# A stencil layer and a two-way Mamba layer on one core: centre and first stack of the pointwise product as float16 pairs, the depthwise chain's second half in PSUM, tile loads in three parts

## The chip, the cores and the metric

The kernel runs on one core of a Trainium2 chip. The metric is device time in microseconds (us) of one execution, the median of three. It was 6567.02 us before the change (6566.49 to 6568.94).

## What is computed

The input x is 8 x 128 x 128 x 128 (batch, channel, row, column), float32. Two layers follow one another.

```python
s = nnstacking(x)                        # 5 shifted copies: 640 channels
y = conv1(s) + conv2(s, dilation 8) + conv3(s, dilation 12)   # all depthwise
x = conv4(y) + x                         # 640 -> 128 channels, 1x1
o = silu(dw3x3(lin1(x)))                 # 1x1, then depthwise 3x3
s = fc_in(o)                             # 128 -> 32, tokens = rows x columns
y1, y2 = mamba2(s), flip(mamba2(flip(s)))
o = batchnorm(fc_out(y1 + y2))
x = sigmoid(conv4_(o)) * x + x
```

The Mamba block has an inner width of 64, a state of 64 and ends in a root-mean-square norm over 64 values (with 1e-5 added to the mean square).

## The kernel before

**Phase A** (128 channels, one after the other). TensorE convolves one channel of all batches with banded matrices, in three float16 products of high and low parts. Four of the five stacks go to DRAM through `ya` and `st_d`, the fifth (the centre stack) through `y4` and `s4_d`. ScalarE evicts two rows of four and the centre stack (`evict`, L758 and L762) and splits inputs (L747, L749); VectorE evicts the others (L974), prepares taps (`centre_taps`, L952 to L957) and splits (L964, L966). SyncE issues every DMA in order: for each channel `load_channel` (L474, L479) of the channel after next, then `store_channel` (L486, L491, L494). GpSimd does nothing.

**Phase B** (8 batches of 32 tiles of 128 x 512). `run` writes one order by hand for all engines: `step(t, g)` handles tile t of the current batch's convolution work and group g of the batch before it for the Mamba work. The first batch has no g (steps of t alone), the next seven have both, then comes a part with g alone (the tail), which also multiplies finished tiles and takes statistics of them (`past`). Every batch ends in steps with t alone and a serial piece `after` (`pre` on VectorE). A tile's convolution work is spread over steps: `pointwise` (step t+1), `lin` (t+2), `borders` and `begin_block_conv` (t+3), `block_conv`, silu, `fc`, `rest_of_s` (t+4).

- TensorE: `exponents` (L1396 to L1398), `carried` (L1431), `inputs` (L1361 to L1370), `pointwise` part 0 (L1313 centre, L1314 first stack), `pairs` (L1377, L1386), `pointwise` part 1 (L1316 second stack, L1318 to L1321 third and fourth, each as a product of 508 columns and one of the 4 columns that wrap), `chunk_states` (L1409), `lin` (L1329), `turned` (L1455), `products` (L1421), `fc` (L1338). Products of float32 are two instructions each in the trace.
- VectorE: `carried_part` (L1128), five taps of the 3x3 chain (L1033, j = 2 to 6), `norm` (L1140 sum, L1142 adds the constant), `scaled_x` (L1096), j = 7, `scaled_b` (L1100), `mixes` (L1106), j = 8 and the last sum (L1038), `take_conv` (L1010), `states` (eight of L1116), `sums` (two of L1122), `rest_of_s` (L1044).
- ScalarE: `decays` (table load and exponential, L834), `inputs` (table load L819, L819, L821), `squares` (L839), L826, L829, `smooth` (L806), `take_lin` (L780), `take_y` (L844), `late` (L813), `borders` (L788, L789), `begin_block_conv` (L798, j = 0 and 1), then the next step's `decays`.
- GpSimd: `gated` (L698, L701), `params` (L680 to L684), `normed` (L706 power, L708), `spread` (two of L692), `correct` (L669, L672).
- SyncE: `load_s4` of group g+2 (L530), then a wait for `x1_done` of tile t-1, its store (L545), the seven loads of tile t+1 (`load_y`, L517 to L522), `store_y` (L535, L536), the s stores (L557).

The 3x3 chain has two accumulators, `chain = [bank[6][:], wk([P, T])]`: even taps go to a PSUM bank, odd ones to SBUF. The PSUM bank `misc_bank` holds the result of `lin` until L780 and that of `fc` until L1044.

**Phase C** multiplies again, gates and writes the output. The change doesn't touch it.

Of the kernel before, what the change touches and what calls it, by code (L numbers as in the profile page):

```python
# [5 lines left out]
F32 = mybir.dt.float32  # L6
# [35 lines left out]
WSCALE = 1024.0  # L42

# [64 lines left out]
def program(nc, a):  # L108
    with ExitStack() as ctx:
# [85 lines left out]
        cbias = sb("cbias", [P, 1])  # L195
        half = sb("minus_half", [P, M * 2])
# [49 lines left out]
        ed = [wk([P, B, NE]) for k in range(2)]  # L246

# [3 lines left out]
        yt = [arena[:, 18 * T + k * 7 * T:18 * T + k * 7 * T + 5 * T].rearrange("p (s t) -> p s t", t=T) for k in range(2)]  # L251
        xt = [arena[:, 18 * T + k * 7 * T + 5 * T:18 * T + k * 7 * T + 6 * T] for k in range(2)]
# [6 lines left out]
        chain = [bank[6][:], wk([P, T])]  # L259
# [76 lines left out]
        yfix_done = sem("yfix_done")  # L336
        conv_done = sem("conv_done")
        x1_done = sem("x1_done")
# [106 lines left out]
        def _(sp):  # L445
# [42 lines left out]
            def store_rest(ch):  # L488
# [3 lines left out]
                sp.wait_ge(out_act, ch.count(7))  # L492
                sp.sem_inc(passed, 1)
                sp.dma_start(s4_c[ch.c], y4[ch.slot].rearrange("p b w -> p (b w)")).then_inc(ya_stored[ch.slot], 16)  # L494
# [18 lines left out]

            def load_y(n):

                for s, to, fr in ((0, 0, W), (1, W, 0)):
                    sp.dma_start(yt[n.slot][:, s, to:to + 3 * W], st_t[n.b, :, s, n.i, fr:fr + 3 * W]).then_inc(y_loaded[n.slot], 16)  # L517
                for s, to, fr in ((0, 3 * W, 0), (1, 0, 3 * W)):
                    sp.dma_start(yt[n.slot][:, s, to:to + W], st_t[n.b, :, s, n.i, fr:fr + W]).then_inc(y_loaded[n.slot], 16)
                sp.dma_start(yt[n.slot][:, 2:4, :], st_t[n.b, :, 2:4, n.i, :]).then_inc(y_loaded[n.slot], 16)  # L520
                sp.dma_start(yt[n.slot][:, 4, :].rearrange("p (r w) -> p r w", w=W), s4_t[n.b, :, :, n.i, :]).then_inc(y_loaded[n.slot], 16)
                sp.dma_start(xt[n.slot], x_d[n.b, :, bass.ds(n.i * T, T)]).then_inc(y_loaded[n.slot], 16)  # L522
# [15 lines left out]
            def step(t, g):  # L538
                if g and not (g.known and g.c > NT - 3):
                    load_s4(g.back(-2))  # L540
                u = t and t.on(1)
                if u:
# [3 lines left out]
                if t and (not t.known or t.c < NT):  # L546
                    load_y(t.next(1))
# [28 lines left out]
            def lead_in(t):  # L576
                load_y(t)

# [54 lines left out]
        def _(pool):  # L633
# [19 lines left out]
            pool.tensor_copy(ident_h[:], ident[:]).then_inc(prep, 1)  # L653
# [57 lines left out]
            def step(t, g):  # L711
# [14 lines left out]
                if n:  # L726
                    correct(n)
# [884 lines left out]
```

## Time and profile before

| what | value |
|---|---|
| median of three runs | 6567.02 us |
| profiled execution | 6578.6 us, span 6576.9 us |
| phase A | 27 to 1406 us |
| phase B, first batch | 1406 to 1830 us |
| phase B, seven batches with both parts | 1830 to 5587 us |
| tail | 5587 to 6054 us |
| phase C with its start | 6054 to 6577 us |
| TensorE, VectorE, ScalarE, GpSimd busy | 88%, 70%, 54%, 36% |
| mean granted TensorE clock | 0.936 of full speed |

Times of instructions are from one profiled execution, which took 11.6 us more than the median. Busy time tells how full an engine is; the waits and the chain of work tell which one the others wait for. A line number stands for every instruction that it issues.

### The profile page before, as it was taken

How to read it: one execution, taken by the hardware profiler on the slowest of the kernel's cores; microseconds unless marked ns; L12 is line 12 of the kernel's file. 1: busy time of each engine (PE TensorE's matmuls, PEld its weight loads, DVE VectorE, ACT ScalarE, POOL GpSimd, SP SyncE). 2: the span in 40 equal slices, each digit the busy share in tenths (PEclk: the TensorE clock that was granted, in tenths of full speed). 3: DMA queues.
4: the chain of work that ended last, by engine and by line, in shares of the span. 5: the costliest groups of instructions: out<-in, count | busy, mean ns of one | idle time of the engine just before them, and what ended most of it. 6: DMA issues, size and time to landing. Idle time of an engine off the chain costs nothing.

```text
span 6576.9 us, 242737 instructions
## 1 busy us (share of the span) xinstructions
PE 5765.0 (88%) x89252; PEld 3189.0 (48%) x89252; DVE 4580.8 (70%) x8970; ACT 3554.8 (54%) x5626; POOL 2384.6 (36%) x3353
## 2 busy tenths in 40 slices
PE   8999999976679969969969988996996997998666
PEld 4444444432246646646646655664664664554222
DVE  4555555535569969969978986996996997776433
ACT  4555555533256646646656655664664664443555
POOL 0000000000046636636646655664663663554000
PEclk9999999988789989989989998998998998999888
DMA  7999999977646646646646655664664664665999
GB/s 281 334 334 335 332 336 336 333 262 167 154 140 184 181 123 183 187 120 188 184 122 183 183 160 145 186 185 125 184 184 120 183 182 144 183 181 166 388 426 411
DMA packets 851837, 1435.81 MB, mean 218 GB/s; under 512 B 106384, under 2 KB 550640, under 8 KB 792944
## 3 DMA queue, kind: packets, MB, share of 16 engines
q1 hardware_dynamic: 851440, 1430.90, 68.3%
q8 instruction: 203, 3.33, 0.2%
q14 instruction: 194, 1.59, 0.1%
HBM read 865.37 MB, written 565.19 MB: 218 GB/s over the span
## 4 chain that ended last, share of the span: by engine, by line
PE 33%; DVE 17%; issue 9%; DMA 9%; ACT 8%; DVEq 1%; SPq 1%; POOL 1%; ACTq 0%; POOLq 0%
DVE arena L1116 4%; PE bank L1370 4%; DMA result<-arena 3%; PE bank L1361 3%; DMA arena<-in_x 3%; PE bank L1316 2%; PE bank L1313 2%; PE bank L1421 2%; PE bank L1320 2%; PE bank L1314 2%; DMA arena<-y_spill 2%; PE bank L1329 2%; PE bank L1318 2%; ACT L834 2%; DVE bank L1033 2%
## 5 line engine op out<-in xcount | busy, mean ns | idle before, releaser
L1262 PE MATMUL bank<-arena 32*128 32x512 f16 x15360 | 880.1, 375 | 19.8 <-DVE arena L966 10.3
L1033 DVE SCALAR_TENSOR_TENSOR bank<-arena,dww,bank 128x512 f32<-128x512 f32 x1024 | 763.2, 745 | 35.1 <-ACT bank L798 35.1
L806 ACT ACTIVATE arena<-arena,dwb 128x512 f32<-128x512 f32 x256 | 184.9, 722 | 1101.9 <-DVE arena L1038 1101.9
L1033 DVE SCALAR_TENSOR_TENSOR arena<-arena,dww 128x512 f32<-128x512 f32 x768 | 772.3, 1006 | 0.0
L974 DVE TENSOR_SCALAR arena<-bank 128x512 f32<-128x512 f32 x512 | 329.7, 686 | 635.3 <-PE bank L1262 635.3
L706 POOL TENSOR_TENSOR rs<-ssq,minus_half 128x8 f32<-128x8 f32 x256 | 518.8, 2026 | 435.9 <-DVE ssq L1142 431.6
L698 POOL TENSOR_TENSOR arena<-arena 128x512 f32<-128x512 f32 x256 | 324.1, 1266 | 934.5 <-DVE arena L1128 934.5
L1262 PEld LDWEIGHTS bank<-arena 32*128 32x128 f16 x15360 | 371.4, 91 | 516.1 <-issue 107.8
L1116 DVE SCALAR_TENSOR_TENSOR arena<-arena,bank 128x64 f32<-128x64 f32 x2048 | 572.5, 280 | 68.4 <-PE bank L1409 3.6
L758 ACT ACTIVATE arena<-bank 128x512 f32<-128x512 f32 x512 | 276.5, 592 | 525.8 <-PE bank L1262 525.8
L658 POOL MEMSET arena<- 128x780 f32 x2 | 1.5, 747 | 1403.6 <-SPq L511 1403.6
L1275 PE MATMUL bank<-arena 32*32 32x512 f16 x15360 | 468.6, 375 | 0.0
L1361 PE MATMUL bank<-arena,wbc_h 128*64 128x512 f16 x3072 | 435.3, 394 | 18.9 <-DVE arena L1128 1.6
L1536 PE MATMUL bank<-arena,wfin 128*128 128x512 f32 x512 | 315.7, 775 | 153.6 <-DMA arena<-y_spill 145.8
L701 POOL TENSOR_TENSOR arena<-arena 128x512 f32<-128x512 f32 x256 | 392.0, 1531 | 20.1
L1370 PE MATMUL bank<-wtok_h,arena 128*128 128x128 f16 x6144 | 389.3, 220 | 0.0
L1219 DVE SCALAR_TENSOR_TENSOR arena<-arena 128x512 f32<-128x512 f32 x256 | 172.5, 690 | 297.8 <-ACT arena L893 163.9
L1313 PE MATMUL bank<-arena,w 128*128 128x512 f32 x512 | 294.5, 658 | 97.4 <-DMA arena<-in_x 96.4
L1370 PEld LDWEIGHTS bank<-wtok_h,arena 128*128 128x128 f16 x6144 | 345.5, 98 | 55.1 <-issue 55.1
L1338 PE MATMUL bank<-arena,fcdt 128*48 128x256 f32 x1024 | 180.2, 430 | 213.5 <-ACT arena L806 200.3
L834 ACT ACT_TABLE_LOAD x248 | 318.2, 1283 | 56.2 <-PE bank L1398 39.9
L819 ACT ACT_TABLE_LOAD x256 | 328.4, 1283 | 4.6
(226 smaller groups left out, 12330.7 us busy)
## 6 DMA issues: line engine op xcount, KB each, us to landing
stack_spill<-arena SPq DMA_DIRECT2D x256, 1024.0 KB, 4.0
arena<-stack_spill SPq DMA_DIRECT2D x257, 512.0 KB
arena<-s_spill SPq DMA_DIRECT2D x1024, 128.0 KB
arena<-stack_spill SPq DMA_DIRECT2D x514, 192.0 KB
arena<-y_spill SPq DMA_DIRECT2D x72, 1024.0 KB, 9.7
arena<-center_spill SPq DMA_DIRECT2D x257, 256.0 KB
arena<-in_x SPq DMA_DIRECT2D x257, 256.0 KB
arena<-in_x_planes SPq DMA_DIRECT2D x128, 512.0 KB, 6.0
```

What stands on the lines that cost most here:

```text
L701: pool.tensor_tensor(yz[:], ysum[:], zs[:], ALU.mult).then_inc(yz_done, 1)
L706: pool.tensor_tensor(rs[:], ssq[:], half[:], ALU.pow).then_inc(rs_done, 1)
L819: act.activation(Bs[:], pb[0][:], ACT.Silu, bias=cbB[:, 0:1], scale=1.0 / WSCALE).then_inc(bs_done, 1)
L834: act.activation(Lm.rearrange("p d m t -> p (d m t)"), ex_bank[:], ACT.Exp).then_inc(l_done, 1)
L974: dve.tensor_scalar(ya[ch.slot][:, hb * HB:(hb + 1) * HB, r, :], bank[r][:].rearrange("p (b w) -> p b w", w=W), 1.0 / WSCALE, None, ALU.mu ...
L1033: dve.scalar_tensor_tensor(rows(acc_odd) if j == 7 else sum_j, block_source(u, j), dww[:, j:j + 1], sum_j, ALU.mult, ALU.add).then_inc(dw_ ...
L1116: dve.scalar_tensor_tensor(dst, own[:, k, :], pd[g.slot][:, k:k + 1], pb[2 + k % 2][:, o:o + DI], ALU.mult, ALU.add).then_inc(h_done, 1)
L1262: ins = mm(bank[r][:], tw[g, j * TG:j * TG + 4 * MB], xx[g, bs, XB + COFF[j]:XB + COFF[j] + W], start=n == 0, stop=n == len(work) - 1)
L1275: ins = mm(bank[4 + hb][q * MB:(q + 1) * MB, :], tw[g, j * TG + 4 * MB:(j + 1) * TG], xx[g, hb * HB:(hb + 1) * HB, XB + COFF[j]:XB + COFF[ ...
L1313: mm(out, w4[:, 4, :], y[:, 4], start=True, stop=False)
L1361: ins = mm(pb[k][dir_rows(d), :], wbc_h[:, hw, d, k * DS:(k + 1) * DS], s4[g.slot][d][:, hs_, :], start=n == 0, stop=n == 2)
L1370: ins = mm(pb[2 + m // 2][:, o:o + P], s4[g.slot][d][:, hs_, m * P:(m + 1) * P], wtok_h[:, hw, d, :], start=False, stop=m % 2 + d == 2 and ...
```

## The change

1. `chain` becomes `[bank[6][:], misc_bank[:]]`: odd taps accumulate in the PSUM bank that `lin` and `fc` use. ScalarE waits for `sl_done` (L1044 of the same step) before j = 1; TensorE's `lin` waits for j = 7.
2. Centre and first stack are multiplied as float16 pairs: three products of one pass each in place of one float32 product. The centre stack is split in phase A by GpSimd and stored as pairs; the first stack is split in each step, its high part by ScalarE at the end of the step, its low part by GpSimd after `correct`. Results of phase A are scaled by 0.25 and the weights by 4.
3. Second, third and fourth stack: one float32 product of 512 columns each; the loads put the shifted stacks one word off.
4. Loads of a tile are issued in three parts: first stack and centre after `first_done` (TensorE's first-stack products of the tile two before), the others after `conv_done`, x after `x1_done`. There are seven as before, with the same sizes; those of the first and second stack stay parted in rows of three and one.
5. The norm's constant moves from VectorE (L1142) to GpSimd.

```diff
-        chain = [bank[6][:], wk([P, T])]
+        y0h = wk([P, 2, T], F16)
+        chain = [bank[6][:], misc_bank[:]]
 # SyncE, store_rest
-                sp.wait_ge(out_act, ch.count(7))
+                sp.wait_ge(y4_split, ch.count(2))
 # SyncE, step
+                n = t.next(1) if t and (not t.known or t.c < NT) else None
+                if n:
+                    if u:
+                        sp.wait_ge(first_done, u.count())
+                        sp.sem_inc(passed, 1)
+                    load_first(n)
+                    if u:
+                        sp.wait_ge(conv_done, u.count())
+                        sp.sem_inc(passed, 1)
+                    load_y(n)
                 if u:
                     sp.wait_ge(x1_done, u.count())
...
-                if t and (not t.known or t.c < NT):
-                    load_y(t.next(1))
+                if n:
+                    load_x(n)
 # GpSimd, phase A
+            def split_center(ch):
+                pool.wait_ge(ya_stored[ch.slot], ch.back(2).dma(4))
...
+                pool.wait_ge(out_act, ch.count(7))
...
+                pool.tensor_copy(y4p[ch.slot][:, :, 0, :], y4[ch.slot]).then_inc(y4_split, 1)
+                pool.wait_ge(y4_split, ch.count(2, 1))
...
+                pool.tensor_tensor(y4p[ch.slot][:, :, 1, :], y4[ch.slot], y4p[ch.slot][:, :, 0, :], ALU.subtract).then_inc(y4_split, 1)
 # GpSimd, steps: after correct(n)
+            def first_stack(n):
+                pool.wait_ge(y0_split, n.count(2, 1))
+                pool.tensor_tensor(y0h[:, 1, :], yt[n.slot][:, 0, :], y0h[:, 0, :], ALU.subtract).then_inc(y0_split, 1)
 # GpSimd, normed
-                pool.tensor_tensor(rs[:], ssq[:], half[:], ALU.pow).then_inc(rs_done, 1)
-                pool.wait_ge(rs_done, g.count())
+                pool.tensor_tensor(rs[:], ssq[:], eps[:], ALU.add).then_inc(rs_done, 1)
+                pool.wait_ge(rs_done, g.count(2, 1))
+                pool.tensor_tensor(rs[:], rs[:], half[:], ALU.pow).then_inc(rs_done, 1)
+                pool.wait_ge(rs_done, g.count(2))
 # ScalarE, phase A evict: one more wait, y4_split of the channel two before
 # ScalarE, begin_block_conv
                     for j in range(2):
+                        if j == 1:
+                            act.wait_ge(sl_done, t.at(4).count())
 # ScalarE, at the end of step, after begin_block_conv(t)
+            def first_stack(n):
+                act.wait_ge(y_loaded[n.slot], n.dma(7))
+                act.wait_ge(first_done, n.back(1).count())
+                act.activation(y0h[:, 0, :], yt[n.slot][:, 0, :], ACT.Copy).then_inc(y0_split, 1)
 # VectorE, norm
-                dve.wait_ge(sum_done, g.count(2, 1))
-                dve.tensor_scalar(ssq[:], ssq[:], DI * 1e-5, None, ALU.add).then_inc(sum_done, 1)
 # TensorE, pointwise
-                        mm(out, w4[:, 4, :], y[:, 4], start=True, stop=False)
-                        mm(out, w4[:, 0, :], y[:, 0], start=False, stop=False)
+                        for n, (hw, hs_) in enumerate(((0, 0), (0, 1), (1, 0))):
+                            mm(out.rearrange("p (r w) -> p r w", w=W), w4c_h[:, hw, :], yc[u.slot][:, :, hs_, :], start=n == 0, stop=False)
+                        pe.wait_ge(y0_split, u.count(2))
+                        for hw, hs_ in ((0, 0), (0, 1), (1, 0)):
+                            ins = mm(out, w40_h[:, hw, :], y0h[:, hs_, :], start=False, stop=False)
+                        ins.then_inc(first_done, 1)
                     else:
                         mm(out, w4[:, 1, :], y[:, 1], start=False, stop=False)
                         pe.wait_ge(yfix_done, u.count(4))
-                        mm(out[:, :, 0:W - 1], w4[:, 2, :], y[:, 2, :, 1:W], start=False, stop=False)
-                        mm(out[:, :, W - 1:W], w4[:, 2, :], y[:, 2, :, 0:1], start=False, stop=False)
-                        mm(out[:, :, 1:W], w4[:, 3, :], y[:, 3, :, 0:W - 1], start=False, stop=False)
-                        mm(out[:, :, 0:1], w4[:, 3, :], y[:, 3, :, W - 1:W], start=False, stop=True).then_inc(conv_done, 1)
+                        mm(out, w4[:, 2, :], yr[u.slot][:, 1:T + 1], start=False, stop=False)
+                        mm(out, w4[:, 3, :], yl[u.slot][:, 0:T], start=False, stop=True).then_inc(conv_done, 1)
 # TensorE, lin
+                    pe.wait_ge(dw_chain, t.at(4).count(8, 6))
```

## Rows read from the trace of the kernel before

**Rows 1.** Windows: us, busy PE, PEld, DVE, ACT, POOL, clock, DMA share, GB/s
```profile
200.00:1400.00 1200.00, 1191.71 (x32240) 557.16 (x32236) 626.07 (x1339) 635.21 (x1006) 0.00 (x0) 1.00 0.91 333
...
1560.00:1780.00 220.00, 147.52 (x376) 63.11 (x376) 124.29 (x190) 65.50 (x132) 15.12 (x76) 0.81 0.71 165
...
3000.00:3200.00 200.00, 197.64 (x2719) 121.58 (x2718) 184.41 (x353) 131.20 (x216) 127.55 (x180) 1.00 0.68 188
```
**Rows 2.** L1128, one a step, in 2440 to 2860 us: first and last start
```profile
L1128 DVE TENSOR_TENSOR arena<-bank,arena x28: 678/690/692, 2448.7 to 2846.8; 128x512 f32<-128x512 f32 x28
```
**Rows 3.** The chain of work: start, us, engine, what it writes, line
```profile
2712.23 0.59 PE bank L1338 x4
...
2729.26 0.70 DVE arena L1128
```
**Rows 4.** ScalarE in order of time, end of one step and start of the next
```profile
2714.40 0.71 ACT L798 ACTIVATE arena<-arena,dww 128x512 f32<-128x512 f32 x1
2715.13 1.28 ACT L834 ACT_TABLE_LOAD   x1
...
2719.49 0.63 ACT L839 ACTIVATE arena<-arena 128x512 f32<-128x512 f32 x1
...
2728.82 0.71 ACT L798 ACTIVATE arena<-arena,dww 128x512 f32<-128x512 f32 x1
```
**Rows 5.** VectorE in order of time, from the norm to the step's end
```profile
2720.15 0.69 DVE L1140 TENSOR_REDUCE ssq<-arena 128x8 f32<-128x512 f32 x1 [0.97 <-ACT arena L839]
...
2721.22 0.69 DVE L1096 TENSOR_TENSOR arena<-arena 128x512 f32<-128x512 f32 x1 [0.18 <-issue]
...
2728.92 0.41 DVE L1044 TENSOR_TENSOR arena<-bank,arena 112x256 f16<-112x256 f32 x1
```
**Rows 6.** TensorE: pointwise and what follows it; float16 products of phase A
```profile
2717.44 1.08 PE L1313 MATMUL bank<-arena,w 128*128 128x512 f32 x2
...
2719.21 0.60 PE L1377 MATMUL bank<-ident,arena 128*128 128x128 f32 x4
...
2720.37 1.12 PE L1316 MATMUL bank<-arena,w 128*128 128x512 f32 x2
...
2723.48 0.69 PE L1409 MATMUL bank<-arena 64*64 64x64 f32 x32
...
803.34 3.43 PE L1262 MATMUL bank<-arena 32*128 32x512 f16 x60 [0.17 <-issue]
```
**Rows 7.** Groups of instructions in 2440 to 2860 us
```profile
L1033 DVE SCALAR_TENSOR_TENSOR arena<-arena,dww 128x512 f32<-128x512 f32 x85 | 91.0, 1070 | 0.0
L1033 DVE SCALAR_TENSOR_TENSOR bank<-arena,dww,bank 128x512 f32<-128x512 f32 x114 | 84.8, 744 | 0.7 <-ACT bank L798 0.7
...
L701 POOL TENSOR_TENSOR arena<-arena 128x512 f32<-128x512 f32 x28 | 44.8, 1600 | 2.2
...
L698 POOL TENSOR_TENSOR arena<-arena 128x512 f32<-128x512 f32 x28 | 35.5, 1267 | 93.0 <-DVE arena L1128 93.0
```
**Rows 8.** SyncE's own waits in 2500 to 2800 us: total, times, longest
```profile
SPq L544 <- DVE arena L1010: 37.2, 21, 2.8
```
**Rows 9.** First batch: L1010, one a step, and TensorE's wait for a load
```profile
L1010 DVE SCALAR_TENSOR_TENSOR arena<-bank,cbias,arena x32: 744/750/751, 1434.4 to 1792.8; 128x512 f32<-128x512 f32 x32
...
1645.78 2.07 PE L1313 MATMUL bank<-arena,w 128*128 128x512 f32 x2 [5.31 <-DMA arena<-in_x]
```
**Rows 10.** Phase A in order of time
```profile
803.21 1.83 ACT L762 ACTIVATE arena<-bank 128x512 f32<-128x512 f32 x3 [0.90 <-PE bank L1275]
...
805.28 0.33 SPq L494 DMA_DIRECT2D center_spill<-arena  x1
...
807.08 0.76 SPq L479 DMA_DIRECT2D arena<-in_traw  x1
...
813.47 0.15 DVE L952 TENSOR_TENSOR mid_w<-arena 128x5 f32<-128x5 f32 x1
...
816.88 0.85 ACT L749 ACTIVATE arena<-arena 128x800 f16<-128x800 f32 x1
```

More of the change, by code:

```diff
@@ L42 @@
 WSCALE = 1024.0
+YSCALE = 0.25
+GAP = 2
 CREDIT = 128
@@ L512, in _, with load_first, load_x @@
             sp.dma_start(edges[:].rearrange("p r n k -> p (r n k)"), e_d).then_inc(edges_loaded, 16)
+            def load_first(n):
+                sp.dma_start(yt[n.slot][:, 0, 0:T - W], st_t[n.b, :, 0, n.i, W:T]).then_inc(y_loaded[n.slot], 16)
+                sp.dma_start(yt[n.slot][:, 0, T - W:T], st_t[n.b, :, 0, n.i, 0:W]).then_inc(y_loaded[n.slot], 16)
+                sp.dma_start(ycw[n.slot], s4_t[n.b, :, :, n.i, :]).then_inc(y_loaded[n.slot], 16)
             def load_y(n):
[L516 to L521, printed above, removed]
+                sp.dma_start(yt[n.slot][:, 1, W:T], st_t[n.b, :, 1, n.i, 0:T - W]).then_inc(y_loaded[n.slot], 16)
+                sp.dma_start(yt[n.slot][:, 1, 0:W], st_t[n.b, :, 1, n.i, T - W:T]).then_inc(y_loaded[n.slot], 16)
+                sp.dma_start(yrl[n.slot], st_t[n.b, :, 2:4, n.i, :]).then_inc(y_loaded[n.slot], 16)
+            def load_x(n):
                 sp.dma_start(xt[n.slot], x_d[n.b, :, bass.ds(n.i * T, T)]).then_inc(y_loaded[n.slot], 16)
@@ L576, in lead_in @@
             def lead_in(t):
+                load_first(t)
                 load_y(t)
+                load_x(t)
             def load_past(g):
@@ L653, in _ @@
             pool.tensor_copy(ident_h[:], ident[:]).then_inc(prep, 1)
+            pool.memset(eps[:], DI * 1e-5).then_inc(prep, 1)
+            pool.wait_ge(prep, 18)
             pool.wait_ge(ready, 1)
+            def split_center(ch):
+                pool.wait_ge(ya_stored[ch.slot], ch.back(2).dma(4))
+                pool.sem_inc(passed, 1)
+                pool.wait_ge(out_act, ch.count(7))
+                pool.sem_inc(passed, 1)
+                pool.tensor_copy(y4p[ch.slot][:, :, 0, :], y4[ch.slot]).then_inc(y4_split, 1)
+                pool.wait_ge(y4_split, ch.count(2, 1))
+                pool.sem_inc(passed, 1)
+                pool.tensor_tensor(y4p[ch.slot][:, :, 1, :], y4[ch.slot], y4p[ch.slot][:, :, 0, :], ALU.subtract).then_inc(y4_split, 1)
+            with pool.Fori(0, C // 2) as v:
+                for k in range(2):
+                    split_center(Chan(v, k))
             pool.wait_ge(a_end, 1)
@@ L758, in evict @@
                         act.activation(ya[ch.slot][:, bs, r, :], bank[r][:].rearrange("p (b w) -> p b w", w=W), ACT.Copy,
[L759 removed]
+                                       scale=YSCALE / WSCALE).then_inc(out_act, 1)
                 act.wait_ge(rows_done, ch.count())
+                act.wait_ge(y4_split, ch.back(2).count(2))
                 for hb, to, fr in ((0, slice(0, P), slice(0, P)), (1, slice(0, DS), slice(DS, P)), (1, slice(DS, P), slice(0, DS))):
                     act.activation(y4[ch.slot][to, hb * HB:(hb + 1) * HB, :], bank[4 + hb][fr, :].rearrange("p (b w) -> p b w", w=W),
[L763 removed]
+                                   ACT.Copy, scale=YSCALE / WSCALE).then_inc(out_act, 1)
             split(Chan(0, 0))
@@ L837, in squares @@
                 act.wait_ge(yz_done, g.count())
-                act.wait_ge(sum_done, g.back(1).count(2))
+                act.wait_ge(sum_done, g.back(1).count())
                 act.activation(ysq[:], yz[:], ACT.Square).then_inc(ysq_done, 1)
@@ L864, in step @@
                     begin_block_conv(t)
+                if t and (not t.known or t.c < NT):
+                    first_stack(t)
             def after(b):
@@ L937, in _ @@
                 link(dve.tensor_tensor(w_h[:, 1], w[:], w_h[:, 0], ALU.subtract))
-            dve.wait_ge(aprep, 1)
+            dve.wait_ge(aprep, 2)
+            link(dve.tensor_scalar(w4[:], w4[:], 1.0 / YSCALE, None, ALU.mult))
+            for w_h, k in ((w4c_h, 4), (w40_h, 0)):
+                link(dve.tensor_copy(w_h[:, 0], w4[:, k, :]))
+                link(dve.tensor_tensor(w_h[:, 1], w4[:, k, :], w_h[:, 0], ALU.subtract))
             link(dve.tensor_scalar(nega[:], nega[:], -1.0, None, ALU.mult))
```

44 lines of the change are left out of this document (29 added, 15 removed).

## The prediction, made before the changed kernel was run

> **What bounds the kernel now.** I read the windows first. Phase A is TensorE's: busy 1191.7 of 1200 us [rows 1]. In the seven batches with both parts TensorE is busy 197.6 and VectorE 184.4 of 200 us [rows 1], and one step takes (2846.8 - 2448.7) / 27 = 14.74 us [rows 2]. Two engines that full say little about which one the others wait for, so the chain of work comes next. It isn't one engine's list: it runs along TensorE to `fc` (L1338) at 2712.23, over ScalarE, into VectorE, and back to TensorE after L1128 at 2729.26 [rows 3]. It passes once through each engine in two steps. The timelines of its parts show two stretches without a gap. From the last chain start of ScalarE (L798, j = 1, 2714.40) over two table loads to the norm on VectorE (2720.15) are 5.75 us [rows 4, 5]. From the norm to the end of L1044 (2728.92 + 0.41) are 9.18 us, all VectorE [rows 5]. Together 14.93 us, already about the length of a step. The one thing that keeps them from being a ring is that j = 1 does not wait for L1044: the next one starts at 2728.82, 0.5 us before L1044 has ended [rows 4, 5]. The first batch, without Mamba work, is set by loads: TensorE stands 5.31 us for one [rows 9], the clock is at 0.81 and tiles come every (1792.8 - 1434.4) / 31 = 11.56 us [rows 1, 9].
>
> **The steps with both parts.** The change closes that ring. j = 1 now writes the bank that L1044 reads, so ScalarE waits for L1044, and only then come j = 1, the new copy of the first stack, `decays`, `inputs` and `squares`, for which the next norm waits. The new ring, term by term:
> - norm to the end of L1044: 9.18 us [rows 5]. L1142 goes. L1096 starts 1.07 us after the norm now [rows 5]; behind one another such operations start about 0.62 apart (the norm lasts 0.69), so -0.45: 8.73.
> - L1044's end to j = 1: between 0.03 us (from L839's end, 2719.49 + 0.63, to the norm) and 0.18 (L1096 after its wait for L1142) [rows 4, 5]; I take 0.14, since this handover too goes to another engine that stands ready.
> - j = 1 to the norm: 5.75, plus the copy. The float32 copies of this size take 0.63 to 0.71 [rows 4]; behind one another they start some 0.1 sooner than that. +0.58: 6.33.
>
> Sum 15.2 us against 14.74: **+0.46 a step**. It holds where there are both a group and a chain, steps 4 to 31 of seven batches: 28 x 7 x 0.46 = +90 us. Bounds: 15.0 (copy and handover at their cheapest) gives +50, 15.5 gives +147. VectorE gets to the norm early in this ring: after L1044 it has L1128 and five taps, about 0.6 + 5 x 0.66 = 3.9 us of the 6.5, so it stands some 2.5 us before each norm.
>
> GpSimd runs beside ScalarE's part. After the copy (j = 1 + 1.3 us) it subtracts, then does L698 and L701 for L839, on which ScalarE squares. A two-input operation of this size takes 1.27 (L698) to 1.60 (L701) [rows 7]: 1.3 + 0.1 + 1.27 + 1.35 + 1.6 = 5.6 us after j = 1, and ScalarE itself arrives there after 5.09 + 0.58 = 5.7 [rows 4]. A tie; with 1.60 for each it is 6.2 and the step 15.6 to 15.7, which is the heavy side of the range. Behind GpSimd's new wait are queued L698 and L701 alone; its other work follows the norm and has 2 us to spare.
>
> TensorE: part 0 takes 2719.21 - 2717.44 = 1.77 us [rows 6]. Float16 products of 512 columns run four side by side in phase A, 60 in 3.43 us, so one takes 4 x 3.43 / 60 = 0.23 [rows 6]; six are 1.37, -0.40. Part 1 takes 2723.48 - 2720.37 = 3.11 [rows 6] and becomes three products of 1.77 / 2 = 0.88, 2.65: -0.46. In all -0.9 us a step, and in the ring it buys nothing: TensorE is not in it. Its wait for the first stack's low part costs nothing either: that is ready 2.7 us after j = 1, and part 0 asks for it 3.8 us after (L1128, L1361 to L1370 and the three centre products lie between). The wait of `lin` for j = 7 is covered too: L1100, for which L1409 waits, is behind j = 7 on VectorE.
>
> VectorE's taps: those with the sum in SBUF take 1070 ns in the mean, those in the bank 744 [rows 7]. Three a step: about 1.0 us a step less. It falls into the 2.5 us that VectorE stands, so I count nothing; if that cover were gone it would be up to 1.0 us a step. The Trainium skill (GPSIMD Engine Reference, "1. Specifications") says that GpSimd's SBUF interfaces are shared with VectorE and contended by VectorE instructions with two SBUF inputs. The trace agrees: the slow ones are those with two SBUF inputs. By that rule alone the change would gain 1.0 us a step, 200 us; it is the mechanism of the first rival.
>
> Steps 1 to 3 of a batch have no chain yet and are TensorE's: -0.9 x 3 x 7 = **-19**. The tail has 32 steps in which VectorE's norm is followed by L1096 as here; -0.45 at most, but the constant now lengthens GpSimd's way to the power by about as much: **-5** (0 to -14).
>
> SyncE issues sixteen DMAs a step in order, as before. Now it stands 37.2 / 21 = 1.8 us a step for `x1_done` [rows 8], so its own work is some 12.9 of the 14.74. Its two new waits stand ahead of `x1_done`, and behind them are queued the x1 store, `load_x`, `store_y`, the s stores and the next `load_s4`. The three parts are issued in the order in which TensorE and VectorE free them (part 0, part 1, L1010), so only the last wait ends late; between L1010 and the next part 0 are some 8 us of the 15.2, and 10 of the DMAs, at 0.8 us each, just fit. The loads are for a tile whose products start more than a step later. Cost 0; if a store or `load_s4` came 1 us late, the buffers, loaded two groups ahead, would still cover it.
>
> **The first batch.** The loads of the first part leave earlier, which shortens TensorE's wait for them. Against it stands a new way through the step's end: j = 1, copy, subtraction, three products, part 1, `lin`, L780, `fc`, L813, j = 1, by my count 1.3 + 1.4 + 0.69 + 2.65 + 4.1 = 10.1 us; the last term is `lin` 0.88, L780 with its handovers 1.1, and 2.17 from `fc` to j = 1 (2714.40 - 2712.23 [rows 3, 4]). In it TensorE stands 3.6 us before the first stack. The granted clock already averages 0.81 in this stretch [rows 1], and after a wait of 5.31 us two instructions of L1313 take 2.07 instead of 1.08 us [rows 6, 9]; if it falls here as well the way is 12.5. So between (10.1 - 11.56) x 31 = -45 and (12.5 - 11.56) x 31 = +29; I take **0**.
>
> **Phase A.** GpSimd's split (copy and subtraction of 1024 columns) comes between the end of L762 (805.04) and the centre store, and the taps' load for a later channel is queued behind that store on SyncE. From 805.04 until those taps are wanted (L749 at 816.88) are 11.8 us. Used are 0.24 to the store, 1.80 to L479, the load (issued 807.08, wanted by L952 at 813.47: 6.4 at most) and 0.9 for the taps [rows 10]: 9.3. The split by twice L698's and L701's time is 2.5 to 3.2 for the subtraction; the copy has one input and lies between 1.0 and that. I take 1.3 + 2.5 = 3.8, 1.3 over the room, or 0.65 a channel, since the loop spans two. But a later issue finds a shorter queue (DMA share 0.91 [rows 1]), which should give most of it back: **+10**, bounds 0 and 128 x 0.65 = +83. The last channel's split and a few set-up operations: **+4**. The Trainium skill (GPSIMD Engine Reference, "4.1 Engine selection") has two-input operations at about half VectorE's speed and one-input ones near its rate. By it the copy is the cheap one, as I took it; no row shows such a copy.
>
> **Sum.** 90 - 19 - 5 + 0 + 10 + 4 = +80 on the profiled execution's 6578.6 us: 6659. That execution is 11.6 above the median, so the forecast is **6647 us**.
>
> **Rivals.**
> - *The ring does not bind (faster).* If VectorE's stretch to L1044 ends before ScalarE is ready for j = 1, the two-step chain of rows 3 stays: -0.9 on TensorE, -0.45 on VectorE, +0.58 on ScalarE, in two steps, -0.4 a step: -78 + 10 + 4 - 19 - 5 = -88, 6479 us. It decides from a stretch of 8.2 us instead of 8.7. For it: both engines' work shrinks by 1 us. Against it: the stretch is solid VectorE work.
> - *The ring at its cheapest, loads at their best.* +50 - 45 - 19 - 5 + 4 = -15: 6552 us, and 6543 with the tail at its best. For it: the split loads aim at the one stretch that waits for loads.
> - *Heavy.* GpSimd slower than ScalarE in the ring (15.5, +147) and phase A over its room (+40): 147 + 40 - 19 - 5 + 4 = +167, 6734 us. For it: L701's 1600 ns beside VectorE's work. Against it: the taps that slow it leave SBUF.
> - *The bank move does nothing for VectorE:* its taps stay at 1070 ns. In the ring that is hidden and the forecast stands.
>
> **Chances.** Forecast 0.50, heavy 0.20, ring not binding 0.15, cheapest 0.15. The range holds all but the faster rival: 6543 to 6734. What can be told from no change is 0.2%, 13 us. Slower by more: heavy, and nearly all of the forecast's, 0.68. Faster: 0.15 and half of the cheapest, 0.22. Within: 0.10.
>
> **What would show it.** Right: L1128 every 15.2 us; j = 1 starts within 0.2 us after L1044's end; VectorE idle 2 to 3 us before L1140, released by L839; TensorE with gaps in each step at a clock of 1.00; L1033 at 745 ns throughout. Wrong: steps of 14.3 or less with VectorE or TensorE full; j = 1 well after L1044; a phase A longer than 1410 us by more than 50, with TensorE waiting for ScalarE or VectorE; L839 released by GpSimd's L701 by more than 0.3 us, which would be the heavy case.

## The result and the profile after

The changed kernel takes **6697.1 us** (median of four runs, 6687.9 to 6703.3) against 6568.0 for the kernel before on the same chip: ratio 1.0195, 95% interval 1.0177 to 1.0212. The forecast was 6647. The profiled execution took 6699.7 us, span 6697.9, clock 0.936, against 6578.6 for the one before: the two profiled executions are 121 us apart.

The stages first, each from the start of one instruction to the start of another:

| stage | before | after | difference | forecast |
|---|---|---|---|---|
| phase A, to the last eviction of the centre stack | 1405.0 | 1468.3 | +63.3 | +10 |
| first batch, first to last L1010 (now L1085) | 358.5 | 363.0 | +4.5 | 0 |
| seven batches with both parts | 3724.0 | 3778.8 | +54.8 | +71 (90 - 19) |
| tail | 487.7 | 488.0 | +0.3 | -5 |
| the rest (gaps, phase C) | 601.7 | 599.8 | -1.9 | +4 |

So the steps did what was expected, and phase A lost as much again.

The windows of the changed kernel, columns as in [rows 1]:

```profile
200.00:1400.00 1200.00, 1147.40 (x30768) 533.24 (x30764) 750.88 (x1281) 608.92 (x960) 342.46 (x214) 0.99 0.87 319
1560.00:1780.00 220.00, 145.49 (x337) 55.07 (x336) 119.36 (x182) 74.45 (x147) 32.64 (x94) 0.79 0.61 160
3000.00:3200.00 200.00, 187.40 (x2700) 111.49 (x2697) 148.92 (x307) 130.50 (x209) 132.20 (x201) 0.99 0.69 180
```

In the steps VectorE fell from 184.4 to 148.9 busy of 200 us and TensorE from 197.6 to 187.4, and yet a step is longer. Both have room now; the time is in a ring that neither fills. In phase A TensorE, full before, stands for 53 us of 1200.

**The ring.** ScalarE's timeline of the changed kernel, one step, from the second chain start (j = 1) to the squares:

```profile
2675.91 0.69 ACT L861 ACTIVATE bank<-arena,dww 128x512 f32<-128x512 f32 x1
2676.98 0.69 ACT L861 ACTIVATE bank<-arena,dww 128x512 f32<-128x512 f32 x1 [0.37 <-DVE arena L1119]
2677.61 0.61 ACT L875 ACTIVATE arena<-arena 128x512 f16<-128x512 f32 x1
2678.24 1.28 ACT L903 ACT_TABLE_LOAD   x1
...
2682.60 0.63 ACT L908 ACTIVATE arena<-arena 128x512 f32<-128x512 f32 x1
```

VectorE's timeline of the same step, norm (L1215, was L1140), `scaled_x` (L1171, was L1096), remainder (L1119, was L1044) and the next norm:

```profile
2668.11 0.69 DVE L1215 TENSOR_REDUCE ssq<-arena 128x8 f32<-128x512 f32 x1 [2.41 <-ACT arena L908]
2668.82 0.69 DVE L1171 TENSOR_TENSOR arena<-arena 128x512 f32<-128x512 f32 x1
...
2676.52 0.42 DVE L1119 TENSOR_TENSOR arena<-bank,arena 112x256 f16<-112x256 f32 x1
2676.86 0.68 DVE L1203 TENSOR_TENSOR arena<-bank,arena 128x512 f32<-128x512 f32 x1
2677.45 3.38 DVE L1108 SCALAR_TENSOR_TENSOR bank<-arena,dww,bank 128x512 f32<-128x512 f32 x5
2683.26 0.69 DVE L1215 TENSOR_REDUCE ssq<-arena 128x8 f32<-128x512 f32 x1 [2.42 <-ACT arena L908]
```

Read it around: norm 2668.11 to the end of L1119 at 2676.94 is 8.83 us; from there to j = 1 are 0.04; from j = 1 to the next norm 6.28. Sum 15.15, and norm to norm is 15.15. The ring is closed by the two bracketed waits: ScalarE's for L1119 and VectorE's 2.42 us for the squares. j = 1 no longer starts before the remainder has ended, as it did in [rows 4, 5]. The five taps are one row of 3.38 us now, with no tap of 1070 ns [rows 7].

GpSimd's timeline of that stretch (subtraction, then the two products that the squares wait for):

```profile
2678.30 1.16 POOL L729 TENSOR_TENSOR arena<-arena 128x512 f16<-128x512 f32 x1 [3.29 <-ACT arena L875]
2679.41 1.28 POOL L755 TENSOR_TENSOR arena<-arena 128x512 f32<-128x512 f32 x1
2680.77 1.27 POOL L758 TENSOR_TENSOR arena<-arena 128x512 f32<-128x512 f32 x1
```

It is done at 2682.04, 0.56 us ahead of the squares. The tie was decided for ScalarE, because the product that took 1600 ns beside taps in SBUF [rows 7] takes 1.27 beside taps in the bank.

**Phase A.** The waits in 200 to 1400 us (total, times, longest), first SyncE's own queue at the centre store in the kernel before:

```profile
SPq L493 <- ACT arena L762: 140.6, 112, 1.7
```

The same wait in the changed kernel:

```profile
SPq L509 <- POOL arena L700: 467.7, 107, 4.9
```

The waits of the engines in the same stretch:

```profile
DVE mid_w L1027 <- DMA arena<-in_traw: 190.7, 93, 3.0
...
ACT arena L809 <- DVE arena L1032: 67.6, 58, 2.7
...
PE bank L1335 <- ACT arena L818: 43.9, 23, 2.2
```

SyncE stands 4.4 us a channel for GpSimd's subtraction (L700), where it stood 1.3 for L762, with the loads of the next channel behind it. VectorE's first operation on a new channel's taps then stands 1.8 us a channel for their load. TensorE loses its 43.9 us in 23 places only. The loss isn't even: from one start of L1027 to the next, 134 to 1447 us, 28 channels of 117 take over 11.6 us (up to 13.3) and the others about 10.8. One of the long ones in the timeline, first VectorE:

```profile
644.09 0.17 DVE L1027 TENSOR_TENSOR mid_w<-arena 128x5 f32<-128x5 f32 x1 [2.54 <-DMA arena<-in_traw]
644.29 1.06 DVE L1029 TENSOR_TENSOR mid_t<-mid_mask,mid_w 128x160 f32<-128x160 f32 x1
645.39 2.28 DVE L1032 TENSOR_TENSOR arena<-arena,mid_t 128x160 f32<-128x160 f32 x1
```

GpSimd's split of the centre stack beside it:

```profile
644.14 1.04 POOL L697 CAST arena<-arena 128x1024 f16<-128x1024 f32 x1 [7.18 <-ACT arena L823]
645.36 2.13 POOL L700 TENSOR_TENSOR arena<-arena 128x1024 f16<-128x1024 f32 x1 [0.18 <-POOL arena L697]
```

ScalarE, which needs L1032:

```profile
647.71 0.87 ACT L809 ACTIVATE arena<-arena 128x800 f16<-128x800 f32 x1 [2.65 <-DVE arena L1032]
```

And TensorE, which needs ScalarE:

```profile
649.60 3.43 PE L1335 MATMUL bank<-arena 32*128 32x512 f16 x60 [2.12 <-ACT arena L818]
```

Two small operations of 160 columns, 0.33 us each where nothing disturbs them, take 1.06 and 2.28 us: each ends 0.17 to 0.18 us after the GpSimd operation that runs beside it (645.18 and 647.49). The late load has pushed them under the cast and the subtraction. ScalarE's split waits for them, TensorE for ScalarE. In this channel they cost 2.7 us more than undisturbed, and TensorE stood 2.12: lateness without the disturbance might have cost it nothing. No kernel here has late taps with GpSimd idle, so that stays open.

**The first batch.** Waits in 1560 to 1780 us:

```profile
POOL arena L729 <- ACT arena L875: 123.9, 18, 7.6
...
PEld bank L1389 <- POOL arena L729: 67.7, 18, 3.8
...
PE bank L1389 <- POOL arena L729: 58.8, 18, 3.3
```

TensorE stands 58.8 / 18 = 3.3 us a step before the first stack's products, for the subtraction of GpSimd. The wait for a load [rows 9] has been exchanged for this one, and the batch is as long as it was.

### The profile page after: what moved, and what is told of

Its sections match the earlier page's. It is cut to its first block, busy times and chain, and to the rows that moved or that the text cites. A ratio compares the mean times of both kernels' runs of the same rounds, so it can differ in the third digit from the quotient of the medians.

```text
span 6697.9 us, 245197 instructions
## 1 busy us (share of the span) xinstructions
PE 5674.0 (85%) x88740; PEld 3010.8 (45%) x88740; DVE 4502.9 (67%) x8719; ACT 3706.7 (55%) x5882; POOL 2978.1 (44%) x4122
## 4 chain that ended last, share of the span: by engine, by line
DVE 17%; PE 16%; issue 15%; ACT 13%; DMA 8%; POOL 5%; DVEq 2%; ACTq 1%; SPq 1%; POOLq 0%
DVE arena L1191 5%; DMA result<-arena 4%; PE bank L1524 3%; ACT L888 3%; ACT L903 3%; DVE bank L1108 2%; DVE arena L1108 2%; DMA arena<-y_spill 2%; ACT arena L888 2%; DMA arena<-in_x 1%; ACT arena L908 1%; PE bank L1445 1%; DVE arena L1175 1%; DVE arena L1181 1%; PE bank L1436 1%
## 5 line engine op out<-in xcount | busy, mean ns | idle before, releaser
L1108 DVE SCALAR_TENSOR_TENSOR bank<-arena,dww,bank 128x512 f32<-128x512 f32 x1536 | 1058.0, 751 | 35.0 <-ACT bank L861 35.0
L869 ACT ACTIVATE arena<-arena,dwb 128x512 f32<-128x512 f32 x256 | 184.8, 722 | 1009.0 <-DVE arena L1113 1009.0
L729 POOL TENSOR_TENSOR arena<-arena 128x512 f16<-128x512 f32 x256 | 296.1, 1156 | 915.7 <-ACT arena L875 915.0
L697 POOL CAST arena<-arena 128x1024 f16<-128x1024 f32 x128 | 135.9, 1062 | 1029.4 <-ACT arena L823 1029.4
L818 ACT ACTIVATE arena<-bank 128x512 f32<-128x512 f32 x512 | 275.3, 589 | 499.4 <-PE bank L1335 499.4
L1215 DVE TENSOR_REDUCE ssq<-arena 128x8 f32<-128x512 f32 x256 | 175.2, 684 | 539.3 <-ACT arena L908 539.3
L765 POOL TENSOR_TENSOR rs<-rs,minus_half 128x8 f32<-128x8 f32 x256 | 422.4, 1650 | 20.1
L755 POOL TENSOR_TENSOR arena<-arena 128x512 f32<-128x512 f32 x256 | 325.1, 1270 | 193.5 <-DVE arena L1203 193.5
L861 ACT ACTIVATE bank<-arena,dww 128x512 f32<-128x512 f32 x512 | 348.8, 689 | 83.8 <-DVE arena L1119 75.8
L903 ACT ACT_TABLE_LOAD x248 | 318.2, 1283 | 52.6 <-PE bank L1473 39.9
L1404 PE MATMUL bank<-arena,lin 128*128 128x512 f32 x512 | 292.2, 653 | 49.8 <-DVE arena L1108 49.8
L758 POOL TENSOR_TENSOR arena<-arena 128x512 f32<-128x512 f32 x256 | 323.9, 1265 | 20.1
```

Of the source, the lines that this page charges most:

```text
L755: pool.tensor_tensor(ysum[:], t1[:], t2[:], ALU.add).then_inc(ysum_done, 1)
L765: pool.tensor_tensor(rs[:], rs[:], half[:], ALU.pow).then_inc(rs_done, 1)
L861: act.activation(chain[j].rearrange("p (r w) -> p r w", w=W), block_source(u, j), ACT.Copy, scale=dww[:, j:j + 1]).then_inc(begun, 1)
L903: act.activation(Lm.rearrange("p d m t -> p (d m t)"), ex_bank[:], ACT.Exp).then_inc(l_done, 1)
L1108: dve.scalar_tensor_tensor(rows(acc_odd) if j == 7 else sum_j, block_source(u, j), dww[:, j:j + 1], sum_j, ALU.mult, ALU.add).then_inc(dw_ ...
```

## The experiments

My theory: the ring through the bank's release sets the step, and in phase A SyncE's queue behind the centre store delays the taps. The rivals: the step hangs on GpSimd's or ScalarE's added work whatever the bank does, and phase A on GpSimd's contention with VectorE.

Each kernel is the changed one with the edit shown, unless it says otherwise; `...` marks what an edit leaves out. e1, e4, e5, e6, e7, e10 and e11 ran once. The step is norm to norm on VectorE, mean over 2540 to 2740 us; all stage times are from one profiled execution of each. For the time, the kernel before took 6560.6, 6562.9 and 6562.4 us beside the kernels of the three groups (e1 to e4, e5 to e8, e9 to e11).

| kernel | time, us | phase A to | first batch | seven batches | step |
|---|---|---|---|---|---|
| before | 6568.0 | 1405.0 | 358.5 | 3724.0 | 14.73 |
| changed | 6697.1 | 1468.3 | 363.0 | 3778.8 | 15.13 |
| e1 taps in SBUF | 6728.5 | 1476.2 | 362.4 | 3799.6 | 15.18 |
| e2 copy early | 6544.1 | 1482.6 | 318.0 | 3657.8 | 14.59 |
| e3 loads ahead | 6638.1 | 1405.5 | 361.1 | 3776.7 | 15.14 |
| e4 before, unused split | 6563.1 | 1406.2 | 344.9 | 3724.1 | 14.79 |
| e5 sums last | 6611.8 | 1474.5 | 361.1 | 3687.1 | 14.65 |
| e6 constant on VectorE | 6786.6 | 1482.0 | 361.9 | 3850.3 | 15.51 |
| e7 loads in one lump | 6721.9 | 1491.0 | 364.5 | 3774.5 | 15.16 |
| e8 copy early, loads ahead | 6470.9 | 1406.1 | 314.7 | 3657.2 | 14.58 |
| e9 e8 and sums last | 6412.5 | 1406.5 | 318.2 | 3598.2 | 14.19 |
| e10 before, bank alone | 6580.1 | 1405.4 | 338.3 | 3745.0 | 14.97 |
| e11 e8, taps in SBUF | 6443.7 | 1405.1 | 321.5 | 3627.5 | 14.32 |

### e1: the odd taps back in SBUF

```diff
+        chain_odd = sb("chain_odd", [P, T])
...
-        chain = [bank[6][:], misc_bank[:]]
+        chain = [bank[6][:], chain_odd[:]]
...
-                        if j == 1:
-                            act.wait_ge(sl_done, t.at(4).count())
...
-                    pe.wait_ge(dw_chain, t.at(4).count(8, 6))
```

> The changed kernel with the odd taps' accumulator in SBUF again (a buffer of its own), without ScalarE's wait for L1044's work (now L1119) before j = 1 and without TensorE's wait for j = 7; all else as changed. Ring theory: the ring opens, and a step with both parts falls from 15.13 us to the two-step chain's 14.4 (-0.9 on TensorE, -0.45 on VectorE, +0.6 for the copy on ScalarE, over two steps), so some 28 x 7 x 0.75 = 145 us less than the changed kernel, about 6550. The odd taps go back to about 1070 ns. Rival (the copy alone costs the time, the bank is free): the step stays at 15.0 to 15.1 and the time within 30 us of the changed kernel. Phase A stays at 1468 us by both.

6728.5 us, one run; step 15.18. The ring theory missed its number, and the rival's (15.0 to 15.1, within 30 us) are nearly met. The link that the ring theory named is gone: ScalarE's j = 1 starts while L1118, the remainder, still runs. ScalarE in the timeline:

```profile
2702.03 0.71 ACT L860 ACTIVATE chain_odd<-arena,dww 128x512 f32<-128x512 f32 x1
2702.64 0.61 ACT L874 ACTIVATE arena<-arena 128x512 f16<-128x512 f32 x1
...
2707.98 0.63 ACT L907 ACTIVATE arena<-arena 128x512 f32<-128x512 f32 x1 [0.24 <-POOL arena L759]
```

VectorE's remainder:

```profile
2701.91 0.42 DVE L1118 TENSOR_TENSOR arena<-bank,arena 112x256 f16<-112x256 f32 x1
```

GpSimd from the subtraction to the second product:

```profile
2703.33 1.15 POOL L730 TENSOR_TENSOR arena<-arena 128x512 f16<-128x512 f32 x1 [2.57 <-ACT arena L874]
2704.45 1.71 POOL L756 TENSOR_TENSOR arena<-arena 128x512 f32<-128x512 f32 x1
2706.24 1.60 POOL L759 TENSOR_TENSOR arena<-arena 128x512 f32<-128x512 f32 x1
```

What took its place is in these rows. The squares (L907) now wait for GpSimd, whose two products take 1.71 and 1.60 us instead of 1.28 and 1.27; it reaches 2707.84. The odd taps on VectorE take 1346 ns in the mean, beside GpSimd (1070 before the change). So there is a second ring: norm, j = 7 and the sum of the chain, silu, `fc`, j = 0 and 1, the copy, subtraction and products on GpSimd, squares, norm. In the changed kernel it has 0.93 us of slack, 0.37 at ScalarE's wait for L1119 and 0.56 at the squares. GpSimd's slower products take 0.76 of that, a longer wait for `fc` (0.52 against 0.41) another 0.11, and the squares start 0.14 after GpSimd has ended: 1.01 together, so the second ring is as long as the first was. That the way runs over silu and `fc` is read from ScalarE's waits, not tested by itself. Both rings go through the copy. Removing the bank alone therefore can't tell the two theories apart: e2 had to show the copy's part, and e10 and e11 the bank's.

### e2: the copy of the first stack ahead of the silu

```diff
 # ScalarE, step
+                if t and (not t.known or t.c < NT):
+                    first_stack(t)
                 if t:
                     smooth(t)
 ...
-                if t and (not t.known or t.c < NT):
-                    first_stack(t)
```

> The changed kernel with ScalarE's copy of the first stack (L875) moved from the end of the step to where ScalarE stands waiting for the silu's input (ahead of smooth); the waits are the same ones. Ring theory: the copy leaves the ring and nothing takes its place, so the step is 15.13 - 0.62 = 14.5 us, 28 x 7 x 0.62 = 122 us less, and the first batch's steps lose up to 1.3 us each, 40 us together: about 6697 - 122 - 20 = 6555. Rival (VectorE's and GpSimd's stretches bound the step by themselves): the step stays above 14.9 and the time above 6650. Phase A unchanged.

(`smooth` is the silu, L869.) 6544.1 us (10 runs, 6532.3 to 6560.3), ratio to before 0.9975 (0.9966 to 0.9985). Step 14.59: the copy, 0.61 us in the ring, gave 0.54 back. Where it stands now, ScalarE waits 3.3 us for VectorE's chain anyway. The first batch fell by 45 us as well, since TensorE no longer waits for the subtraction. This one move turns a loss of 2% into a gain of 0.25%, with phase A still 78 us too long.

### e3 and e4: what phase A waits for

e3 moves SyncE's store of the centre stack behind the next channel's loads; GpSimd's work is untouched. The order of one turn, in short:

```diff
 # SyncE, phase A, per channel
-  load_channel(ch + 2), store_half(0), store_half(1), edges, centre(ch)
+  load_channel(ch + 2), centre(ch - 1), store_half(0), store_half(1), edges
```

> The changed kernel with phase A's SyncE order altered: the centre store of a channel, which waits for GpSimd's split, comes behind the next loads and not ahead of them. Queue theory (the loads of taps stand behind the split): VectorE's waits for in_traw (190.7 us in 200 to 1400 us) go, TensorE's waits for L818 go, and phase A ends near 1410 us as before the change: 58 us less, about 6640. Contention theory (GpSimd's split slows VectorE's L1039 from 1.2 to 1.7 to 2.0 us and that delays TensorE): phase A stays within 15 us of 1468. Phase B unchanged by both.

6638.1 us (6633.7 to 6640.1), ratio 1.0116 (1.0099 to 1.0133); phase A back at 1405.5, 63 us less, step unchanged. VectorE's wait for the taps' load and TensorE's for L818's work are gone from the list of waits.

e4 is the kernel before, with GpSimd's cast and subtraction of the centre stack added in phase A into a buffer that nothing reads, and ScalarE's eviction of the centre stack two channels later waiting for them.

```diff
+                pool.tensor_copy(y4p[ch.slot][:, :, 0, :], y4[ch.slot]).then_inc(y4_split, 1)
+                pool.tensor_tensor(y4p[ch.slot][:, :, 1, :], y4[ch.slot], y4p[ch.slot][:, :, 0, :], ALU.subtract).then_inc(y4_split, 1)
```

> The kernel before the change, with GpSimd's two operations on the centre stack added in phase A, into a buffer that nothing reads; the centre store is the old one and waits for ScalarE alone. Queue theory: phase A ends within 8 us of the 1406 us of before, and the time is within 15 us of 6568. Contention theory: L964 takes 1.7 to 2.0 us in place of 1.2, and phase A ends 30 to 60 us later, at 1436 or more.

6563.1 us, one run; phase A 1406.2. GpSimd's work by itself costs nothing, although it does slow VectorE. VectorE's split of the input (L964 in the kernel before, 1213 ns in the mean there) as a group of e4, 200 to 1400 us:

```profile
L981 DVE TENSOR_TENSOR arena<-arena 128x1024 f16<-128x1024 f32 x111 | 209.7, 1889 | 0.0
```

The small operation on the taps in e4 (minimum, median, maximum):

```profile
L974 DVE TENSOR_TENSOR arena<-arena,mid_t x111: 325/326/326, 203.7 to 1383.4; 128x160 f32<-128x160 f32 x111
```

The same operation in the changed kernel:

```profile
L1032 DVE TENSOR_TENSOR arena<-arena,mid_t x106: 324/1040/2282, 211.5 to 1389.9; 128x160 f32<-128x160 f32 x106
```

The split of the input takes 0.7 us more and nobody waits for it. The small operations are undisturbed where the taps come in time and slow only where they come late. It takes the queue to make the contention cost something.

### e5 and e6: longer and shorter at a chosen place of the ring

e5 issues the remainder ahead of the two sums on VectorE.

```diff
+                if t:
+                    rest_of_s(t)
                 if g:
                     sums(g)
-                if t:
-                    rest_of_s(t)
```

> Changed kernel, with VectorE's remainder of the convolution's output (L1119, 0.42 us) issued ahead of the two sums of the scan (each 0.4 us) in each step. Ring through the bank's release (L1119 to ScalarE's first tap product): the link moves forward by the sums' 0.8 us, so the step falls from 15.13 to between 14.4 and 14.7 us, and the time by 196 x 0.4 to 0.7 = 80 to 140, to 6560 to 6620. Rival, the ring through GpSimd (copy, subtraction, normalisation) that showed itself when the bank was given back: if it is already as long here, the step stays at 15.0 to 15.2 and the time at 6680 to 6700. Phase A stays at 1468.

6611.8 us, one run; step 14.65. The link was moved forward by the sums' 0.8 us and the step gave 0.48. That remains short of 0.8 because e1's second ring comes next: steps are 14.59 and 14.70 in turn now, no longer the even 15.13. ScalarE at the silu, at `fc`'s result and at the squares:

```profile
2673.43 0.72 ACT L869 ACTIVATE arena<-arena,dwb 128x512 f32<-128x512 f32 x1 [3.83 <-DVE arena L1113]
...
2675.53 0.39 ACT L882 ACTIVATE arena<-bank 112x256 f16<-112x256 f32 x1 [0.32 <-PE bank L1413]
...
2682.58 0.63 ACT L908 ACTIVATE arena<-arena 128x512 f32<-128x512 f32 x1
```

VectorE's norms before and after it:

```profile
2668.65 0.69 DVE L1215 TENSOR_REDUCE ssq<-arena 128x8 f32<-128x512 f32 x1 [1.97 <-ACT arena L908]
...
2683.24 0.69 DVE L1215 TENSOR_REDUCE ssq<-arena 128x8 f32<-128x512 f32 x1 [1.86 <-ACT arena L908]
```

Norm to silu 4.78 us, silu to squares 9.15, squares to norm 0.66: 14.59. Between silu and squares ScalarE stands only for `fc`, neither for the bank nor for GpSimd.

e6 gives the norm's constant back to VectorE, with the waits that go with it.

```diff
-                pool.tensor_tensor(rs[:], ssq[:], eps[:], ALU.add).then_inc(rs_done, 1)
...
+                dve.tensor_scalar(ssq[:], ssq[:], DI * 1e-5, None, ALU.add).then_inc(sum_done, 1)
```

> Changed kernel, with the normalisation's added constant on VectorE again instead of GpSimd. If VectorE stands in the ring from the norm to the bank's release, the step grows by that operation with its wait, 0.3 to 0.45 us: 15.43 to 15.58, and the time by 60 to 88, to 6757 to 6785. Rival, the ring goes by GpSimd only: the step falls by GpSimd's 0.62 us operation less the wait for VectorE, to 14.9 or less, and the time by 40 or more.

6786.6 us, one run; step 15.51, +0.38. One operation of 0.17 us with its wait costs 196 x 0.38 = 74 us (the seven batches took 72 more), since it stands in the ring; GpSimd's 0.57 us, which went, stood outside. Both signs are as the ring says.

### e7: the loads in one lump again

```diff
-                if n:
-                    ... load_first(n) ... load_y(n)
                 if u:
                     sp.wait_ge(x1_done, u.count())
 ...
                 if n:
+                    load_first(n)
+                    load_y(n)
                     load_x(n)
```

> Changed kernel, with all of the next row block's loads issued together behind the end of the convolution's sum, as before the change. Ring theory: nothing that the loads bring is on the ring of the steady steps, so the step stays at 15.13 within 0.05 and the seven batches at 3779 within 10; only the first batch may move, by the placing of the loads, from 363 by -10 to +30. Rival, the loads by parts are what costs: the seven batches fall towards 3724.

6721.9 us, one run: step 15.16, seven batches 3774.5, first batch 364.5, each within 5 us of the changed kernel's. The loads by parts neither cost nor bring anything here. Of the 25 us in the total 23 are phase A's (1491.0), which this edit doesn't touch; over the six kernels with the changed phase A it ended between 1468 and 1491.

### e8 and e9: the remedies together

e8 has the edits of e2 and e3, e9 that of e5 besides.

> The two remedies that worked alone, together: ScalarE's float16 copy of the first stack ahead of its smoothing taps, and in phase A the next channel's loads ahead of the centre's store. If the two costs are independent, the gains add: phase A 1406 as with the loads first, first batch 318, step 14.59, and the time is 6544 - 77 (1483 to 1406) = 6467, between 6455 and 6485, some 90 to 100 below the kernel before the change. Rival, the early first batch of the copied-ahead kernel hung on its late phase A: then half of it, 6480 to 6510.

**6470.9 us** (6470.2 to 6473.7), ratio 0.9860 (0.9844 to 0.9877). e2's and e3's gains add: phase A 1406.1, first batch 314.7, step 14.58. The two costs are independent.

> The three edits together: copy ahead of the smoothing taps, phase A's loads ahead of the centre's store, VectorE's remainder ahead of the sums. If the copy and the sums are both in the same ring, their gains add: the step falls from 14.59 by another 0.48 (what the sums gave alone, 15.13 to 14.65) to 14.1, and the time from 6471 by 92 to 6379, between 6370 and 6400. Rival, another bound stands just under 14.59 (GpSimd's way to the power, or TensorE, with the clock full): 6430 to 6471.

**6412.5 us** (6406.8 to 6416.2), ratio 0.9770 (0.9753 to 0.9788): faster than both kernels. The step fell by 0.39, not 0.48, and the time by 58, not 92. ScalarE in one step of e9:

```profile
3061.45 1.30 ACT L872 ACTIVATE bank<-arena,dww 128x512 f32<-128x512 f32 x2
```

VectorE's remainder in that step:

```profile
3061.36 0.42 DVE L1130 TENSOR_TENSOR arena<-bank,arena 112x256 f16<-112x256 f32 x1
```

j = 0 and 1 run back to back, no wait for the remainder between them: the ring is open. Steps of 14.03 and 14.29 us follow each other in turn, TensorE is busy 192.65 of 200 us. ScalarE's waits for `fc` in this step and the next:

```profile
3060.63 0.38 ACT L893 ACTIVATE arena<-bank 112x256 f16<-112x256 f32 x1 [0.32 <-PE bank L1424]
...
3074.92 0.38 ACT L893 ACTIVATE arena<-bank 112x256 f16<-112x256 f32 x1 [0.56 <-PE bank L1424]
```

They differ by 0.24 us and the steps by 0.26. So the timelines point to e1's second ring, without the copy, as what bounds e9; no run lengthens or shortens it there.

### e10 and e11: the bank by itself

e10 is the kernel before with the odd taps in `misc_bank` and the two waits, nothing else.

> Kernel before, with its odd taps in misc_bank and the two waits that this needs, nothing else of the change. Ring theory, from the changed kernel's 15.13: without the copy (0.54, as the copied-ahead kernel showed) and with the constant on VectorE (0.39, as the kernel with it moved back showed) the step is 14.98, +0.21 to +0.24 on the kernel before, and the time 6563 + 196 x 0.21 to 0.24 = 6604 to 6610; phase A 1405 as before. Rival, the bank alone does no harm, VectorE's faster taps pay for the wait: step 14.5 to 14.77, time 6510 to 6563.

6580.1 us, one run, step 14.97 (expected 14.98). ScalarE's j = 1 in the timeline:

```profile
2670.48 0.69 ACT L800 ACTIVATE bank<-arena,dww 128x512 f32<-128x512 f32 x1 [0.37 <-DVE arena L1046]
```

VectorE's remainder:

```profile
2670.03 0.42 DVE L1046 TENSOR_TENSOR arena<-bank,arena 112x256 f16<-112x256 f32 x1
```

The ring is there with the first edit of the change alone. The total missed low (expected 6604 to 6610): the seven batches gave +21 instead of +41 (the middle steps' +0.24 does not hold over whole batches; why stays open), and the first batch came out at 338.3 instead of 358.5. That stretch is no fixed number for kernels with the loads of before: e4, whose phase B is the same as before's, had 344.9. So a shift of 20 us in it is not told from none.

e11 is e8 with the odd taps in SBUF, as in e1.

> The copied-ahead kernel with the loads first, with the odd taps in an SBUF buffer of their own and no wait for the bank (6471 with them in the bank). If the bank's ring is all that holds the step at 14.59, it falls to 14.0 to 14.3 and the time to 6360 to 6415. Rival, the way over GpSimd, slower beside taps in SBUF (taps 1346 against 752 ns, GpSimd's products 1600 to 1718 against 1270), is as long as the bank's ring: step 14.5 to 14.8, time 6455 to 6515, and the bank is worth nothing or a little.

6443.7 us, one run, step 14.32: between the two theories' numbers. With the copy out of both rings, the bank's ring is the longer one (14.58 against 14.32) and the bank costs 27 us. VectorE's odd taps in PSUM take 750 ns instead of 1239, and the wait that the bank needs takes more than that.

## Why the prediction was right, and where it was off

- **The steps: right in mechanism and size.** 15.2 forecast, 15.13 measured, with terms 8.83 (8.73), 0.04 (0.14) and 6.28 (6.33). e2, e5 and e6 changed the ring at three places (ScalarE's copy, VectorE's order, VectorE's constant) by -0.54, -0.48 and +0.38, each with its sign and near its size; e10 closed it in the kernel before. That VectorE's gain is worth nothing also held: 35 us less work in 200 and no time for it.
- **Steps 1 to 3.** The first three of a batch now follow one another after 12.8, 13.2 and 13.2 us instead of 13.6, 14.1 and 14.0, so -17 over seven batches against -19. What is left for the other 196 steps is 54.8 + 17 = 72 against 90, 0.37 us each.
- **GpSimd in the ring: a tie forecast, 0.56 us of slack measured.** The 1.6 us for L701 was taken from rows beside taps in SBUF; the change itself removed these. The heavy case had its own reason undone, as its "against" said. e1 brought it back.
- **Phase A: the mis-sized term, +63 instead of +10.** The split was sized well: 1.04 + 0.18 + 2.13 = 3.4 us against 3.8 taken. The wait was named rightly, SyncE's queue behind the store of the centre stack, and e3 shows it. What failed is the step "a later issue finds a shorter queue ..., which should give most of it back": of the 0.65 us a channel that it starts from, 0.49 were lost (63 over 128 channels). The queue did shorten in places (issued 808.93, landed by 813.60, 4.7 us where 6.4 at most had been used), but VectorE still stood for the taps in 93 channels of 106, and a second cost stood ready that the sum didn't have: the taps' small operations then lie under GpSimd's own work, L1032 in more than half of the channels, and where both do they last 3.3 us instead of 0.65. The upper bound of that term, 83, holds the 63 of this run; of the six kernels with that phase A two ended at +77 and +78, one at +86. This was also one of the prediction's own signs of being wrong: phase A over 50 us beyond 1410, with TensorE waiting for ScalarE.
- **First batch: 0 forecast, +4.5 measured.** The way through the subtraction was seen ahead of time (TensorE 3.6 us before the first stack forecast, 3.3 measured), and e2, which takes the copy out of it, gave the 45 us. The +4.5 itself is not told from none, since e4 had 344.9 in this stretch with the loads and phase B of before.
- **The tail** did not get its 5 us: its 32 norms span 450.9 us against 451.6, and 451.7 in e6, which has the constant on VectorE. What bounds it was not taken apart.
- Of the rivals, "the ring does not bind" is excluded by e2, e5 and e6, "cheapest" by the 15.13. The prediction calls the contended ports the mechanism of the first one, but that rival's sum has no term for the taps. "The bank move does nothing for VectorE" is wrong on the taps (752 ns throughout) and right on their worth.
- Between the profiled executions the miss is 121 - 80 = 41 us: +53 in phase A, -16 in the seven batches, +4 in the first batch, +5 in the tail, -6 in the rest. The medians' miss is 50, since the execution before lay 11.6 above its median and this one 2.6. That the total came nearer than phase A is luck: the seven batches missed the other way.

## What to carry to other kernels

When an edit reuses a buffer, follow its release to the engine that fills it next: engines with slack can be tied into a ring, and then an operation of 0.17 us inside costs that and its wait, 0.38 us, in every step, while 35 us less work in 200 outside brings nothing. Put an added operation where its engine already waits: the same copy, moved from behind the last wait to ahead of it, gave 0.54 us a step back. Before a store is made to wait for a new producer, see which loads stand behind it in the same queue, and issue those first.

## What was not expected of the hardware

- VectorE's small operations on the taps, both inputs in SBUF, don't merely slow down beside GpSimd, they stand until its operation is over: 160 columns in 2.28 us instead of 0.33, ending 0.18 us after GpSimd's subtraction. The Trainium skill (SBUF — State Buffer, "SBUF: two separate sides") says that the pair of ports that VectorE and GpSimd share is locked for a whole instruction rather than divided. The trace agrees with these ends, and the median of L1032, 1040 ns, says that it happened in more than half of the channels.
- The price goes both ways. GpSimd's product takes 1.27 us beside taps in PSUM and 1.60 to 1.71 beside taps in SBUF; its power of eight columns takes 1.65 in the changed kernel and 2.03 in e1.
- A cast of 1024 columns on GpSimd takes 1.04 us, a subtraction 2.13 to 2.14, a float16 remainder of 512 columns 1.16.
